# A three-layer GRU graph network in 48 pipelined items: five more states turned by way of DRAM, each quarter read back behind its own write, and a later last layer

### What does this kernel compute?

```python
h = maximum(layernorm(x), 0)
A = (adj != 0)
for i in range(3):
    m = h @ weight[i]                    # per graph, 128x128
    aggr = einsum('bst,bsd->btd', A, m)  # A transposed times m
    gi = aggr @ w_ih.T + b_ih ; gh = h @ w_hh.T + b_hh
    r = sigmoid(i_r + h_r) ; z = sigmoid(i_z + h_z)
    n = tanh(i_n + r * h_n)
    h = (1 - z) * n + z * h
out = x + h
```

### Which lines change?

It does five things. (a) `s_landed` becomes one semaphore for each quarter of a bounce slot, and SyncE reads a state back in the same step as its writes, quarter by quarter, each behind its own write; the first layer's input is read back at the end of the same step. (b) States (2,7) and (2,9) to (2,12) go by DRAM in place of the TensorE transposes, and (1,3) goes the other way, copied by ScalarE; so 16 states are turned by TensorE where there were 20, and 27 bounces go by DRAM where there were 23. (c) From group 7 on, item (3,g) comes one round later, and the tail of the order is (2,14), (3,12), (2,15), (3,13), (3,14), (3,15) where it was (3,12), (2,14), (2,15), (3,13), (3,14), (3,15). (d) In the step of the last item, VectorE forms the state of the item two before ahead of `reset_part`, not behind it. (e) The last item's `z * state` is split in halves between GpSimd and VectorE, and adding x likewise in halves on VectorE. One small `nodes0_lo` moves within its step too.

```diff
@@ -34,9 +34,13 @@
 
 
 
+
+LATE = 7
 ORDER = ([(1, 0), (1, 1), (1, 2), (2, 0), (1, 3), (2, 1), (3, 0)]
-         + [i for g in range(4, GROUPS) for i in ((1, g), (2, g - 2), (3, g - 3))]
-         + [(2, GROUPS - 2), (2, GROUPS - 1)] + [(3, g) for g in range(GROUPS - 3, GROUPS)])
+         + [i for g in range(4, LATE) for i in ((1, g), (2, g - 2), (3, g - 3))]
+         + [(1, LATE), (2, LATE - 2)]
+         + [i for g in range(LATE + 1, GROUPS) for i in ((1, g), (2, g - 2), (3, g - 4))]
+         + [(2, GROUPS - 2), (3, GROUPS - 4), (2, GROUPS - 1)] + [(3, g) for g in range(GROUPS - 3, GROUPS)])
 ITEMS = len(ORDER)
 AT = {item: n for n, item in enumerate(ORDER)}
 
@@ -45,7 +49,7 @@
 
 TURNED_FIRST = range(5)
 BOUNCED_FIRST = [g for g in range(GROUPS) if g not in TURNED_FIRST]
-BOUNCED_STATES = [(1, g) for g in range(3, GROUPS - 1)]
+BOUNCED_STATES = [(1, g) for g in range(4, GROUPS - 1)] + [(2, g) for g in (7, 9, 10, 11, 12)]
 TURNED_STATES = [i for i in ORDER if i[0] < LAYERS and i not in BOUNCED_STATES]
 
 
@@ -76,7 +80,7 @@
 
 
 FLIP = ({(0, g): 7 if g == 5 else AT[1, g] - 4 for g in BOUNCED_FIRST}
-        | {i: 8 if i == (1, 3) else AT[i] + 3 for i in BOUNCED_STATES})
+        | {i: AT[i] + 3 for i in BOUNCED_STATES})
 BOUNCES = sorted(FLIP, key=lambda what: (FLIP[what], -what[0]))
 BOUNCE_NO = {what: k for k, what in enumerate(BOUNCES)}
 
@@ -84,7 +88,7 @@
 
 SOON = [i for i in TURNED_STATES if AT[i[0] + 1, i[1]] - AT[i] == 3]
 
-BY_SCALAR = [i for i in TURNED_STATES if (i[0] == 2 or i == (1, 2)) and i not in SOON]
+BY_SCALAR = [i for i in TURNED_STATES if (i[0] == 2 or i in ((1, 2), (1, 3))) and i not in SOON]
 
 COPY_FIRST = [i for i in SOON if i[0] == 2]
 
@@ -174,14 +178,16 @@
-        s_adj, s_xt, s_store, s_landed = (
...
+        s_landed = [[sem(f"s_landed{i}_{j}") for j in range(GPG)] for i in range(SLOTS)]
...
+        s_top, s_kept_last = sem("s_top"), sem("s_kept_last")
@@ -295,13 +301,14 @@
                 for j in range(GPG):
                     sp.dma_start(bounce[k].rearrange("(i d) (j x) -> j d i x", i=GPG, j=GPG)[j],
                                  flipped[j * Q:(j + 1) * Q, k % SLOTS, :].rearrange("d (i x) -> d i x", i=GPG)
-                                 ).then_inc(s_landed[k % SLOTS], 16)
+                                 ).then_inc(s_landed[k % SLOTS][j], 16)
 
             def read_back(what):
                 k = BOUNCE_NO[what]
                 layer, g = what
-                sp.wait_ge(s_landed[k % SLOTS], (k // SLOTS + 1) * GPG * 16)
                 if layer == 0:
+                    for j in range(GPG):
+                        sp.wait_ge(s_landed[k % SLOTS][j], (k // SLOTS + 1) * 16)
                     wait_before(sp, s_kept, done(1, g - SLOTS))
                     sp.dma_start(parts[:, 0, g % SLOTS, :], bounce[k]).then_inc(landed(what)[0], 16)
                     return
@@ -318,18 +326,24 @@
                     sp.dma_start(out[:, g, cols], result[:, g % SLOTS, cols]).then_inc(s_store[g % SLOTS], 16)
 
             def step(m, back):
-                for what in at_step(FLIP, m - 1):
-                    read_back(what)
+
+                flips = sorted(at_step(FLIP, m), key=BOUNCE_NO.get)
+                for what in flips:
+                    write_flipped(what)
+                for what in flips:
+                    if what[0] > 0:
+                        read_back(what)
                 if back[2] is not None and back[2][0] == LAYERS:
                     store(back[2][1])
-                for what in at_step(FLIP, m):
-                    write_flipped(what)
                 for g in at_step(LOAD_X, m):
                     load_x(g)
                 for g in at_step(LOAD_ADJ, m):
                     load_adj(g)
                 for g in at_step(LOAD_X_TURNED, m):
                     load_x_turned(g)
+                for what in flips:
+                    if what[0] == 0:
+                        read_back(what)
 
             for g in range(SLOTS):
                 load_x(g)
@@ -769,12 +783,26 @@
                                       ALU.subtract).then_inc(s_state, 1)
 
 
-            def kept_part(it):
-                layer, g = it
-                n = AT[it]
+            def last_kept():
+                n = ITEMS - 1
+                g = GROUPS - 1
+                cols = half_of(1)
                 dve.wait_ge(s_z, n + 1)
-                dve.tensor_tensor(kept[:, n % 2, :], z_sb[:, n % 2, :], state[:, layer - 1, g % SLOTS, :],
-                                  ALU.mult).then_inc(s_kept, 1)
+                dve.tensor_tensor(kept[:, n % 2, cols], z_sb[:, n % 2, cols], state[:, LAYERS - 1, g % SLOTS, cols],
+                                  ALU.mult).then_inc(s_kept_last, 1)
+
+            def last_with_x(half):
+                n = ITEMS - 1
+                g = GROUPS - 1
+                cols = half_of(half)
+                if half == 1:
+                    dve.wait_ge(s_kept_last, 1)
+                else:
+                    dve.wait_ge(s_kept, n + 1)
+                dve.wait_ge(s_xt[g % SLOTS], (g // SLOTS + 1) * 16)
+                t = kept[:, n % 2, cols]
+                dve.scalar_tensor_tensor(out=t, in0=t, scalar=1.0 / H_SCALE, in1=x_turned[:, g % SLOTS, cols],
+                                         op0=ALU.mult, op1=ALU.add).then_inc(s_with_x, 1)
 
             def last_fresh(half):
                 n = ITEMS - 1
@@ -788,7 +816,7 @@
                 g = GROUPS - 1
                 cols = half_of(half)
                 dve.wait_ge(s_fresh, n + 1 + half)
-                dve.wait_ge(s_with_x, g + 1)
+                dve.wait_ge(s_with_x, g + 2)
                 dve.wait_ge(s_store[g % SLOTS], g // SLOTS * 16)
                 dve.tensor_tensor(result[:, g % SLOTS, cols], kept[:, n % 2, cols], r_sb[:, cols],
                                   ALU.subtract).then_inc(s_state, 1)
@@ -818,23 +846,24 @@
                 else:
                     dve.wait_ge(s_lo, splits(what))
                     src = parts[:, layer, g % SLOTS, :]
-                wait_before(dve, s_landed[k % SLOTS], k // SLOTS * GPG * 16)
+                for j in range(GPG):
+                    wait_before(dve, s_landed[k % SLOTS][j], k // SLOTS * 16)
                 dve.transpose(flipped[:, k % SLOTS, :].rearrange("p (i a s) -> p i a s", i=GPG, s=Q),
                               src.rearrange("p (a i d) -> p i a d", i=GPG, d=Q)).then_inc(s_flip, 1)
 
             def step(m, back):
                 it, b1, b2, _ = back
-                if b2 is not None and it is not None and it != ORDER[-1]:
+                if b2 is not None and it is not None:
                     new_state(b2)
                 if b1 is not None:
                     reset_part(b1)
-                if b2 is not None and b2 != ORDER[-1] and (it is None or it == ORDER[-1]):
+                if b2 is not None and b2 != ORDER[-1] and it is None:
                     new_state(b2)
                 if it is not None:
                     u_lo(it)
                 if m == 0:
                     weights_lo(NN)
-                for what in at_step(FLIP, m):
+                for what in sorted(at_step(FLIP, m), key=BOUNCE_NO.get):
                     flip(what)
                 for g in at_step(STATS_B, m):
                     norm_stats(g, range(2, GPG) if STATS_A[g] < m else range(GPG))
@@ -842,14 +871,13 @@
                         adjacency(1)
                         nodes0_lo(1)
                     norm_moments(g)
+                    if NODES0_LO[3] == m:
+                        nodes0_lo(3)
                     if g in TURNED_FIRST:
                         mean_and_variance(g)
                 for g in at_step(STATS_A, m):
                     if STATS_B[g] > m:
                         norm_stats(g, range(2))
-                for g in at_step(NODES0_LO, m):
-                    if g == 3:
-                        nodes0_lo(g)
                 for g in at_step(ADJACENCY, m):
                     if g > 1:
                         adjacency(g)
@@ -863,8 +891,10 @@
                     if g in TURN0_EARLY:
                         parts0(g)
                 if b1 == ORDER[-1]:
-                    kept_part(b1)
-                if b1 is not None and b1[0] == LAYERS:
+                    last_kept()
+                    last_with_x(1)
+                    last_with_x(0)
+                elif b1 is not None and b1[0] == LAYERS:
                     with_x(b1)
                 for what in at_step(TURN, m):
                     if what in COPY_FIRST:
@@ -959,7 +989,8 @@
                     pool.wait_ge(s_state0, g + 1)
                 pool.wait_ge(s_z, n + 1)
                 wait_before(pool, s_state, n - 1)
-                pool.tensor_tensor(kept[:, n % 2, :], z_sb[:, n % 2, :], state[:, layer - 1, g % SLOTS, :],
+                cols = slice(0, N) if it != ORDER[-1] else half_of(0)
```

(10 more changed lines are left out.)

### Where does the old version spend its time?

How to read it: one execution, slowest core, us unless ns; L and a number is a source line. 1 busy time by engine, 2 the same in 40 slices (tenths; PEclk the granted TensorE clock), 3 DMA queues, 4 the chain that set the end, 5 groups by cost and what they waited for, 6 DMA issues and landing times.

```text
span 243.1 us, 4700 instructions
## 1 busy us (share of the span) xinstructions
PE 230.7 (95%) x1479; PEld 120.4 (50%) x1479; DVE 203.0 (84%) x425; ACT 193.4 (80%) x327; POOL 159.7 (66%) x172
## 2 busy tenths in 40 slices
PE   7799989999979999999999999999999999999981
PEld 2444545554435545455455555454454555554530
DVE  2999999799969979797979989797969678585776
ACT  2698878999869888989899898889876786776752
POOL 1857768899865967686877958686748265344420
PEclk9999999999999999999999999999999999999997
DMA  6845340206968566584848485656365452701012
GB/s 221 322 151 163 107 129 4 88 10 179 228 132 145 161 100 179 102 200 100 182 111 175 130 159 146 94 148 104 96 114 144 101 117 43 131 3 43 3 44 86
DMA packets 74425, 29.75 MB, mean 122 GB/s; under 512 B 52640, under 2 KB 64800, under 8 KB 74400
## 3 DMA queue, kind: packets, MB, share of 16 engines
q1 hardware_dynamic: 74112, 28.85, 49.5%
q10 hardware_dynamic: 288, 0.59, 0.7%
HBM read 19.21 MB, written 10.22 MB: 121 GB/s over the span
## 4 chain that ended last, share of the span: by engine, by line
PE 73%; DVE 10%; DMA 6%; ACT 4%; issue 3%; SPq 2%; DVEq 0%; ACTq 0%
PE ps_r L347 7%; PE ps_z L356 7%; PE ps_z L347 7%; PE ps_z L353 7%; PE ps_r L353 7%; PE ps_r L356 7%; PE ps_n L347 4%; PE ps_n L450 4%; PE ps_n L448 4%; PE ps_n L353 4%; PE ps_n L449 4%; PE ps_n L356 4%; PE ps_u L396 3%; PE ps_u L397 3%; PE ps_turn L458 3%
## 5 line engine op out<-in xcount | busy, mean ns | idle before, releaser
L962 POOL TENSOR_TENSOR kept<-z_sb,state 128x512 f32<-128x512 f32 x47 | 59.8, 1273 | 55.8 <-ACT z_sb L557 48.1
L574 ACT ACTIVATE ps_n<-ps_n,w_hid_sb,back_scale 128x512 f32<-128x512 f32 x47 | 35.3, 751 | 32.4 <-PE ps_n L450 32.4
L752 DVE SCALAR_TENSOR_TENSOR ps_n<-z_sb,ps_n 128x512 f32<-128x512 f32 x47 | 32.3, 688 | 25.7 <-ACT ps_n L574 25.6
L968 POOL TENSOR_TENSOR parts<-state,parts 128x512 f16<-128x512 f32 x32 | 37.2, 1163 | 2.2 <-ACT parts L586 2.2
L557 ACT ACTIVATE z_sb<-ps_z,gate_bias,back_scale 128x512 f32<-128x512 f32 x48 | 37.3, 778 | 1.4 <-PE ps_z L356 1.4
L564 ACT ACTIVATE r_sb<-ps_r,gate_bias,back_scale 128x512 f32<-128x512 f32 x48 | 37.0, 771 | 0.2 <-PE ps_r L356 0.2
L745 DVE SCALAR_TENSOR_TENSOR ps_n<-ps_n,bhn_scaled,r_sb 128x512 f32<-128x512 f32 x48 | 36.0, 750 | 0.0
L738 DVE SCALAR_TENSOR_TENSOR u<-ps_u,u 128x512 f16<-128x512 f32 x48 | 32.6, 680 | 0.5 <-ACT u L580 0.4
L539 ACT ACTIVATE normed<-x_all,shift,inv_std 128x128 f32<-128x128 f32 x64 | 27.7, 500 | 5.4 <-POOL shift L940 5.4
L580 ACT ACTIVATE u<-ps_u 128x512 f16<-128x512 f32 x48 | 28.9, 602 | 3.6 <-PE ps_u L397 3.5
L396 PE MATMUL ps_u<-adj_one,nodes 128*128 128x128 f16 x192 | 26.6, 219 | 1.4 <-DMA nodes<-bounce 1.4
(11 more groups left out here) (112 smaller groups left out, 540.0 us busy)
## 6 DMA issues: line engine op xcount, KB each, us to landing
bounce<-flipped SPq DMA_DIRECT2D x92, 64.0 KB, 2.2
x_all<-in_x_n SPq DMA_DIRECT2D x16, 256.0 KB, 3.5
adj_int<-in_adj SPq DMA_DIRECT2D x16, 256.0 KB, 4.0
x_turned<-in_x_f SPq DMA_DIRECT2D x16, 256.0 KB, 3.4
out_h<-result SPq DMA_DIRECT2D x15, 256.0 KB, 2.8
nodes<-bounce SPq DMA_DIRECT2D x48, 64.0 KB, 3.2
parts<-bounce SPq DMA_DIRECT2D x11, 256.0 KB, 2.7
w_in_sb<-in_w_in ACTq DMA_DIRECT2D x1, 384.0 KB, 4.6
```

Source lines behind the costliest of these rows:

```text
L574: act.activation(to[:, cols], bank[:, cols], ACT.Tanh, bias=bias_ih[:, NN:NN + 1], scale=back_scale[:, NN:NN + 1]).then_inc(s_tanh, 1)
L962: pool.tensor_tensor(kept[:, n % 2, :], z_sb[:, n % 2, :], state[:, layer - 1, g % SLOTS, :], ALU.mult).then_inc(s_kept, 1)
L968: pool.tensor_tensor(part(layer, g, 1), state[:, layer, g % SLOTS, :], part(layer, g, 0), ALU.subtract).then_inc(s_lo, 1)
```

### What were the times without the change?

| what | value |
|---|---|
| median of 3 runs | 245.73 us (244.49 to 247.32) |
| the profiled execution, its own time | 244.89 us |
| span of its profile | 243.1 us, granted clock 0.995 |
| TensorE (PE) busy | 230.7 us, 95% |
| VectorE (DVE) busy | 203.0 us, 84% |
| ScalarE (ACT) busy | 193.4 us, 80% |
| GpSimd (POOL) busy | 159.7 us, 66% |
| chain that ended last, shares | PE 73%, DVE 10%, DMA 6%, ACT 4%, issue 3% |
| bounce writes, DRAM | 92 issues of 64 KB, 2.2 us each to landing |
| reads of bounced states | 48 issues of 64 KB, 3.2 us each to landing |

### What was predicted before the run?

The prediction took TensorE to bound the kernel. Gains of 1.8, 1.4, 0.6 and 0.3 us, together 4.1, less 0.7 us for a copy, net 3.4 us, gave 242.3 us, range 240.4 to 245.2 us.

### Faster or slower?

Run time went up by 2.7%.

The kernel after takes 252.11 us (median of four runs, 252.09 to 252.71); the kernel before, run beside it, took 245.30 us (median of four). The ratio is 1.027, with a 95% interval of 1.022 to 1.032. The profiled execution has a span of 249.7 us, where it was 243.1 us.

A forecast was written before the change was run, and what follows sets the result against it.

The forecast's parts named there:

- the term for SyncE's queue: On SyncE's queue: the later reads were expected to cost nothing.
- The one way to a slower kernel that I named: VectorE late with low parts and resets, five flips reaching TensorE, 6.2 us: about 248.5 us; slower by over 1%: chance 0.06.
- Four turns fewer: On TensorE: four turns fewer, each of eight transposes holding it 0.45 us, were to save 1.8 us.
- The one early wait for a bounced state: TensorE's wait where the bounced (1,3) is first used, between 60 and 80 us, was to go: 1.4 us.
- The copy of (1,3) by a full ScalarE: ScalarE, busy 19.97 of 20 us from 40 to 60 us, copies the turned (1,3): 0.7 us against.
- the swap: Near the end, TensorE's 0.90 us wait for the result behind the reset on VectorE: about 0.6 us saved.
- the tail: One more item between (2,14)'s state and its use, and the last item's halves overlapping: 0.3 us saved, by estimate.
- The five transposes fit on VectorE: Five new flips of 1.23 us each on VectorE were expected to fit, with some lateness of the gates.
- the net of 3.4 us: Whole kernel: gains of 4.1 us together, less 0.7 us for ScalarE's copy of (1,3).

### Why was the prediction wrong?

I forecast 242.3 us with a range of 240.4 to 245.2 us; the kernel took 252.11 us. The step that failed is the term for SyncE's queue: I expected the later reads on it to cost nothing, and I put the added transfers at nothing with them, without a reason. They cost 7.8 us. I had costed the five new trips through DRAM on VectorE alone and never laid SyncE's issues of one round beside TensorE's round. The one way to a slower kernel that I named, five transposes that VectorE hands on to TensorE (about 248.5 us), did not come about.

All times by step below are from one profiled execution of each kernel; a step lasts from the start of one copy `u<-ps_u` on ScalarE to the start of the next, and there are 48.

**The main cause of the measured outcome is the five states' trips through DRAM, which cost 7.8 us in steps 36 to 43.** With the five states turned by TensorE again and everything else as changed the kernel took 245.88 us. That kernel with five unused trips added to SyncE's queue took 252.11 us, and with five unused VectorE transposes added it took 245.70 us. Steps 36 to 43 took 36.0 us before, 43.3 us in the changed kernel, 36.4 us with the five states turned by TensorE again, 43.2 us with the unused trips added to that and 36.4 us with the unused transposes. The 36.44 us hold two turns of 0.45 us that the changed kernel doesn't have, so the loss there is 43.33 - (36.44 - 0.90) = 7.8 us. Of it 6.5 us are TensorE's waits for data from DRAM; the rest, in which TensorE is counted busy, is not assigned. The unused trips brought back 6.7 us, 4.8 us of it waits and about 1.5 us (an estimate) a stretch with a granted clock of 0.50 on TensorE.

**How the trips cost it.** From group 9 of layer 2 on, three tiles go through DRAM in each round of three steps, one in each step, where there were two. One in-order queue issues for each of them four writes and, after they land, one read or four. In the changed kernel a round took the queue 16.45 us, 12.1 us of it issues and 4.4 us waits for landings, and TensorE 13.0 us. The write of state (1,13), issued 0.03 us after its transpose in the kernel before, came 9.7 us after it. The lateness grew by some 3.5 us a round: 3.8, 7.6 and 11.0 us for the states (2,9), (2,10) and (2,11). TensorE waited 5.8 us for states from DRAM. It sees the lateness only once this has used up the time between a transpose and the use of its state, four steps later; that is why steps 18 to 35 are still 1.13 us faster than before.

**What the queue's round is made of stays partly open.** No single term carries it. Unused trips with an eighth of the data and the same eight issues cost nothing (245.88 us), though a round still took the queue 15.6 and then 14.2 us. Unused trips with all the data in two issues cost nothing either (246.11 us), though the DMA engines were then busy for 0.91 of the time from 200 to 216 us and rounds took the queue 15.6 and 16.3 us. Reads two steps behind their writes took all waits for landings off the queue, and the issues became longer instead, up to 0.90 us each in place of 0.60 us, with 256.52 us in the end. Putting the stores and the loads of x on ScalarE's queue brought the changed kernel to 250.02 us and its steps 36 to 43 to 39.4 us. So issues, landings and transfers in flight trade against each other in a round of 14 to 17 us. Both savings that hid the loss brought the read of (1,13) forward, from 197.83 us with the full unused trips to 194.25 and 193.81 us, in kernels whose five turns also give the queue 2.2 us more time. How much of the lateness is the queue's own issues and how much the DMA engines' work stays open.

**Four turns fewer, 1.8 us.** Right in size: a step without a turn takes 4.33 us and one with a turn 4.78 us, 0.45 us apart. Over steps 18 to 35 the changed kernel is 1.31 us faster than with the five states turned (79.52 and 80.83 us), for the three turns that fall there. What the prediction left out is what a turn less brings with it on SyncE's queue.

**The one early wait for a bounced state, 1.4 us.** It went, as forecast: step 10 fell from 5.66 to 4.33 us, though steps 11 to 13 gave 0.5 us back, so 0.85 us is left of it.

**The copy of (1,3) by a full ScalarE, 0.7 us against.** It was 0.91 us in step 7 (4.47 to 5.38 us), 0.6 us net with the two steps behind it.

**The end of the kernel, 0.9 us from the swap and the tail.** From step 44 on it is 0.75 us shorter. In step 47 TensorE's wait for the result on VectorE fell from 0.9 to 0.4 us.

**The five transposes fit on VectorE.** Right: with the five states turned by TensorE again the kernel took 245.88 us, and with five unused transposes added 245.70 us. The forecast took VectorE to have 5 us in 20 free where four of them fall; from 160 to 180 us, where two fall, it had 3.2 us free, and that was enough.

**A term that was missing: 1.4 us in step 14.** It is there in every variant of the changed kernel, also with the five states turned by TensorE (6.18 us, before 4.78 us). The forecast has no term for it. TensorE waits 1.2 us for `result`, which VectorE makes late. The timeline of the kernel after, and then of the kernel before, around that step:

```profile
81.86 1.35 POOL L976 TENSOR_TENSOR nodes<-normed,nodes 128x512 f16<-128x512 f32 x1
82.11 1.64 DVE L830 SCALAR_TENSOR_TENSOR kept<-kept,x_turned 128x512 f32<-128x512 f32 x1
...
83.17 1.71 POOL L993 TENSOR_TENSOR kept<-z_sb,state 128x512 f32<-128x512 f32 x1
...
85.14 0.39 PE L361 MATMUL ps_n<-parts,w_hi 128*128 128x512 f16 x1 [1.21 <-DVE result L782]
```

```profile
81.89 0.67 DVE L802 SCALAR_TENSOR_TENSOR kept<-kept,x_turned 128x512 f32<-128x512 f32 x1
82.10 1.36 POOL L937 TENSOR_TENSOR inv_std<-var_eps,half_neg 128x4 f32<-128x4 f32 x1
...
84.99 1.16 POOL L946 TENSOR_TENSOR nodes<-normed,nodes 128x512 f16<-128x512 f32 x1
```

With the later last layer every item (1,g) from g = 8 on comes one step earlier, and with it GpSimd's work for the norm of that group. Adding x, on VectorE, now meets GpSimd's wide subtraction and takes 1.64 us, not 0.67; GpSimd's next operation takes 1.71 us, where its mean is 1.28. The whole trace bears this out: of the 15 full-width additions of x in the kernel after, the five that began while GpSimd was at work on a 128x512 operation took 1.44 to 1.64 us, and the ten others 0.67 to 0.69 us; before, it was one of 16 (1.45 us). No run of its own tested it. The Trainium skill, "GPSIMD Engine Reference", section "Specifications", says that GpSimd and VectorE share their SBUF interfaces and contend when a VectorE instruction has two SBUF inputs; `kept` and `x_turned` are both in SBUF, and the trace agrees.

The differences of all steps from before to after: -0.30 + 0.91 - 0.34 - 0.85 + 1.40 + 0.39 - 1.13 + 7.33 - 0.75 = 6.7 us, against 6.6 us between the two spans. Without the 7.8 us the change would have gained about 1.2 us of span by this sum, a third of the net of 3.4 us that I had forecast.

### What carries over to other kernels?

Treat the queue that issues DMAs as an engine: add up its issues and its waits for landings over one round of the pipeline, and compare that with the round of the engine that bounds the kernel, before moving work onto it. The kernel before had room: from 144 us on each of its writes went out within 0.1 us of its transpose. Half as many trips again made a round of 16.45 us against 13.0. A surplus on an in-order queue is invisible until the slack is used up, so look for the distance between a producer's end and the issue that belongs to it, and watch whether it grows from round to round.

When two variants lose the same time, look at how: here one lost it in waits, the other in fewer waits and a stretch of TensorE at half clock.

Shifting a pipeline by one step also moves the work beside it into new company; check which operations of VectorE and GpSimd now overlap.

### What did the runs show of the hardware?

- An issue on SyncE's queue takes time of its own, nearly whatever it moves: 0.43 us for 256 KB in whole rows, 0.48 us for 64 KB in pieces of 512 bytes, 0.60 us for 64 KB in 1,024 pieces of 64 bytes. An eighth of the data in 128 such pieces still took 0.43 to 0.46 us. The Trainium skill, "DMA: Bandwidth & Descriptors", section "Issuing engines are not separate DMA queues", says that issuing from several engines only saves the time to start the transfers, which is usually small beside the transfer. Each issue here was indeed small beside its transfer, which took 2.2 us (writes) or 3.2 us (reads) from issue to landing in the kernel before. But on one queue they added up to 12.1 us of a 16.45 us round, and moving 1.1 us of them to ScalarE's queue shortened steps 36 to 43 by 4.0 us and the kernel by 2.1 us in the median.
- An issue can take longer right behind others: 0.90 us for a read of 64 KB in place of 0.60 us with eight of them in a row, and 3.38 us for a store that takes 0.43 to 1.20 us elsewhere, when it followed one transfer of 4,096 pieces of 64 bytes. That it waits for the work ahead of it is likely and was not tested.
- TensorE's granted clock fell to 0.50 (1.2 GHz in place of 2.4) after waits, and not after all of them. With the unused trips it was 0.50 from 214.0 to 217.3 us, when TensorE had been idle for 2.6 us up to 214.37 us; with the reads a step later, from about 209.0 to 212.4 us, when TensorE had waited 2.0 us up to 207.74 us and then worked. In the changed kernel it stayed at 1.00 through waits of 1.7 and 2.4 us. At 0.50 matmuls of 128x512 started 0.43 us apart, at 1.00 0.22 us.
- A DMA share of 0.91 from 200 to 216 us did not by itself delay TensorE, as the transfers that it needed had been issued ahead of the others.
